# A two-routing mixture-of-experts kernel: w1's load and centering moved, square roots by Ln and Exp, logits carried in the rows

## The chip, the cores and the metric

One core of one Trainium2 chip. The metric is the device time of one execution in microseconds (us), lower is better. Engines are named as the profile names them: PE is TensorE (PEld its weight loads), DVE VectorE, ACT ScalarE, POOL GpSimd, SP SyncE. Each engine runs its own list of instructions in order; they meet only at semaphores.

## What is computed

x has 8 batches of 512 tokens of 128 features, so 4096 tokens. Three residual steps, each on a layer-normed x:

```python
x = x + 0.5 * _L0_ffn_ref(_layernorm(x), gate_w, w1, w2)
x = x + _L0_attn_ref(_layernorm(x), a_params, B_w, C_w, D)
x = x + 0.5 * _L0_ffn_ref(_layernorm(x), gate_w, w1, w2)

# _L0_ffn_ref: 8 experts, at most 160 tokens each
logits = tokens @ gate_w
probs = softmax(logits); expert_idx = argmax(probs)
mask1 = one_hot(expert_idx, 8); pos = cumsum(mask1, axis=0) - 1
sec_mask = mask1[:, :, None] * one_hot(pos, 160)      # later tokens are dropped
expert_input = einsum('tec,td->ecd', sec_mask, tokens)
h = relu(einsum('ecd,edf->ecf', expert_input, w1))    # 128 -> 512
expert_output = einsum('ecf,efd->ecd', h, w2)         # 512 -> 128
out = einsum('tec,ecd->td', probs[:, :, None] * sec_mask, expert_output)

# _L0_attn_ref: h_t = ifft(lambda * fft(h_{t-1})) + B u_t ;  y_t = C h_t + D * u_t
```

## The kernel before

The 8 experts have 8 x 160 = 1280 slots, which are 10 slot tiles of 128 (`NS`). A routing `n` (0 or 1) gives each kept token a slot, writes the token numbers to `tok`, and then on POOL's queue runs 10 indirect DMAs that gather the rows into `xg` (`gather`), and later 10 that scatter the new rows (`scatter`). The normalization of a gathered row is never done on the row. Its mean is taken out by centering the weights (w1 and the gate are multiplied by the `center` matrix in `center_w1`; PE writes PSUM, ACT copies it back in `copy_w1`), and 1/deviation goes into the row's final factor `gscale`, since relu commutes with a positive factor.

The work in time order:

1. Head (0 to about 31 us). SP issues the loads: x transposed, small weights, the first half of w1, four experts of w2, the second half of w1, the rest of w2, then a copy of x into `x1_scratch`. PE makes the gate logits; DVE marks the chosen expert (`rate`, `choose`), PE ranks the tokens (`rank`), DVE turns ranks to one-hot codes (`encode`, `encode_place`), PE places the token numbers (`place`), DVE writes `tok` (`index`). PE's written order is `center_w1(0,2)`, `rank`, `center_w1(2,4)`, 8 warm-up matmuls (`keep_warm`), `place`, `center_w1(4,8)`, 4 warm-ups, `slots(0)`.
2. First routing (`slots(0)`). Three lists, `pe_steps`, `dve_steps` and `act_steps`, written by hand and the same for both routings, give each engine its order. On PE `i` transposes a slot tile (waits for its gather), `l` makes a tile's 8 logits, `u` is an expert's first product (4 pieces, relu on ACT between), `d` its second (4 pieces), `o` transposes a tile of results back. On DVE `i` is the tile's mean and variance, `l` scales the logits and takes off the maximum, `f` ends the softmax and makes `gscale`, `d` copies an expert's result out of PSUM, `o` makes the new rows. On ACT `i` copies a transposed tile, `u` is relu, `g` is the deviation of all 10 tiles (Sqrt) and a dummy Exp that loads Exp's table, `e` the softmax's Exp.
3. Scatter, reload by batch, and the recurrence: 8 batches, one loop pass each, over ACT (`deviation`, `normalise`, `turned_part`, `copy_uT`), DVE (`stats`, `shift`, `turn_back`, `carry`, `turn_forth`, `add_back`, `gate_back`), POOL and PE. `gate_back` also makes the next routing's gate logits (`lgs`). In the last batches DVE already marks and ranks the first half of the second routing.
4. Rest of the second routing's numbering, stores of x to `out`, gathers from `out`, `slots(1)`, scatter into `out`.

In `slots`, what orders the engines around the change are these waits: PE's `u` of expert e waits until relu has read the PSUM banks of expert e-1, half by half (`h_sb`); PE's `o` of tile i waits for the copied results of all experts that the tile touches (`eo_sb`); PE's first `o` waits for the logits to be read.

Of the kernel before, what the change touches and what calls it, by code (L numbers as in the profile page):

```python
# [5 lines left out]
def macaron_moe_ssm_kernel(nc, x_in, x_turned, a_params, b_w, c_w, c_w_turned, d_skip, gate_w, w1, w2,  # L6
# [40 lines left out]
    with ctx:  # L47
# [48 lines left out]
        x2 = sb("x2", [P, NT, D])  # L96
# [26 lines left out]
        xg = sb("xg", [P, NS, D])  # L123
# [3 lines left out]
        gsd = sb("gsd", [P, NS])  # L127
        table_load = sb("table_load", [P, 2])
# [44 lines left out]
        x1_dram = nc.dram_tensor("x1_scratch", [T, D], F32, kind="Internal").ap()  # L173
        x_rows = x_in.rearrange("b s d -> (b s) d")
# [15 lines left out]
        d_scatter = sem("d_scatter")  # L190
        d_out = sem("d_out")
# [56 lines left out]
        def steps(text):  # L248
# [14 lines left out]
        @block.sync  # L263
        def _(sp):
            sp.dma_start(center[:, :], const_center).then_inc(d_center, 16)
            for b in range(NB):
                sp.dma_start(xt[:, b * SEQ:(b + 1) * SEQ], x_turned[:, b * SEQ:(b + 1) * SEQ]).then_inc(d_xt[b], 16)  # L267
            sp.dma_start(bw[:, :], b_w).then_inc(d_bw, 16)
            sp.dma_start(cw[:, :], c_w).then_inc(d_cw, 16)
            sp.dma_start(cwT[:, 0:D], c_w_turned).then_inc(d_cwT, 16)  # L270
            sp.dma_start(cl[:, :], const_late).then_inc(d_late, 16)
            for i in range(2):
                h = slice(i * E // 2, (i + 1) * E // 2)
                sp.dma_start(w1s[:, h, :], w1[h].rearrange("e d f -> d e f")).then_inc(d_w1[i], 16)
# [7 lines left out]
            for b in list(range(LAST - 1)) + [LAST, LAST - 1]:  # L282
                if b == LAST:
                    sp.wait_ge(x2_last, 1)
                else:
                    sp.wait_ge(x2_r, b + 1)
                sp.dma_start(tiles(out_rows, b), x2[:, b * TB:(b + 1) * TB, :]).then_inc(d_out, 16)
            sp.wait_ge(d_out, 16 * NB)
            sp.wait_ge(d_scatter, 16 * NS * 2)

        @block.gpsimd
        def _(pool):
# [26 lines left out]
            def gather(n):  # L319
                pool.wait_ge(pool_set, 3)  # L320
                if n == 1:
                    pool.wait_ge(row_sb, NS)
                    pool.wait_ge(d_out, 16 * NB)
                pool.wait_ge(indexed, n + 1)
                for j in range(NS):
                    pool.indirect_dma_start(xg[:, j, :], None, (x_rows, out_rows)[n],  # L326
                                            bass.IndirectOffsetOnAxis(ap=tok[:, j:j + 1], axis=0),
                                            bounds_check=T - 1, oob_is_err=False).then_inc(d_gather[j], 16)

            def scatter(n):  # L330
                if n == 0:
                    pool.wait_ge(d_fill, 16)
                for j in range(NS):
# [42 lines left out]
        def _(act):  # L376
# [5 lines left out]
            nc.scalar.activation(table_load[:, 0:1], eps[:, 0:1], ACT.Sqrt)  # L382
# [20 lines left out]
            def slots(n):  # L403
# [14 lines left out]
                for kind, i in act_steps:  # L418
                    if kind == "i":
                        slot_in(i)  # L420
                    elif kind == "g":
                        act.wait_ge(rated, n * NS + NS)
                        nc.scalar.activation(gsd[:, :], gmv[:, :, 1], ACT.Sqrt, bias=eps[:, 0:1]).then_inc(gsd_r, 1)
                        nc.scalar.activation(table_load[:, 1:2], eps[:, 0:1], ACT.Exp)
                    elif kind == "e":
                        act.wait_ge(lg_r, n + 1)
                        nc.scalar.activation(pe_[:, :, :], lg[:, :, :], ACT.Exp).then_inc(pe_r, 1)
                    else:
                        relu(i)
# [56 lines left out]
            nc.scalar.copy(x2[:, LAST * TB:NT, :].rearrange("p (h r) d -> p h r d", h=2), y_of(LAST)[:, :, :, 0:D])\  # L486
# [4 lines left out]
        def _(dve):  # L491
# [87 lines left out]
            def choose(n, k, t0, wd):  # L579
# [6 lines left out]
                return V.tensor_tensor(chosen[n][k][:, :, t0 - first:t0 - first + wd].rearrange("p e t -> p t e"),  # L586
                                       key[:, ts, :], top_key[:, ts].unsqueeze(2).broadcast_to([P, wd, E]), ALU.is_equal)

            def mark(n, k, parts=(True, True)):
# [12 lines left out]
                else:  # L602
                    wd = (b1 - b0) * TB
                    if parts[0]:
                        dve.wait_ge(y_read, b1)
                        link(rate(lgs[:, b0 * TB:b1 * TB, :].rearrange("p (b c) e -> p b c e", c=TB), b0 * TB, wd))
# [68 lines left out]
            def slots(n):  # L675
                def slot_in(j):
                    dve.wait_ge(d_gather[j], 16 * (n + 1))
                    link(V.bn_stats(gstat[:, j, :], xg[:, j, :]))  # L678
                    V.bn_aggr(gmv[:, j, :], gstat[:, j, :]).then_inc(rated, 1)

                def half_prob():

                    dve.wait_ge(gsd_r, n + 1)
                    link(V.reciprocal(grs[:, :], gsd[:, :]))
                    dve.wait_ge(slot_logits, n + 1)
                    link(V.tensor_tensor(lg[:, :, :], bank[2][:, 0:NS * E].rearrange("p (t e) -> p t e", e=E),
                                         grs[:, :].unsqueeze(2).broadcast_to([P, NS, E]), ALU.mult))
                    link(V.reduce_max(lgx[:, :], lg[:, :, :], axis=AX))
                    V.tensor_tensor(lg[:, :, :], lg[:, :, :], lgx[:, :].unsqueeze(2).broadcast_to([P, NS, E]),
                                    ALU.subtract).then_inc(lg_r, 1)  # L690

                def half_prob_end():
                    dve.wait_ge(pe_r, n + 1)
                    link(V.reduce_sum(psm[:, :], pe_[:, :, :], axis=AX))
                    link(V.reciprocal(prc[:, :], psm[:, :]))
                    link(V.scalar_tensor_tensor(gscale[:, :], grs[:, :], 0.5, prc[:, :], ALU.mult, ALU.mult))

                for kind, i in dve_steps:
                    if kind == "i":
                        slot_in(i)  # L700
                    elif kind == "l":
                        half_prob()
# [3 lines left out]
                    elif kind == "f":  # L706
                        half_prob_end()
# [5 lines left out]
                    else:  # L713
                        dve.wait_ge(row_ps, n * NS + i + 1)
                        V.scalar_tensor_tensor(xnew[:, i, :], bank[2 + i % 2][:, 0:P],  # L715
                                               gscale[:, i:i + 1], xg[:, i, :], ALU.mult, ALU.add).then_inc(row_sb, 1)
# [16 lines left out]
            def stats(b):  # L733
# [5 lines left out]
                if b >= 2:  # L739
                    dve.wait_ge(ssd_r, b - 1)  # L740
# [4 lines left out]
            def shift(b):  # L745

                dve.wait_ge(svar, b + 1)
                dve.wait_ge(ssd_r, b + 1)
# [4 lines left out]
                link(V.reciprocal(srs[:, b % 2, :], ssd[:, b % 4, :]))  # L753
# [38 lines left out]
            def gate_back(b):  # L792

                dve.wait_ge(y_ps, b + 1)
                part_of = lgu[:, :, :].rearrange("p (h r) e -> p h r e", h=2)
# [5 lines left out]
                V.tensor_tensor(lgs[:, b * TB:(b + 1) * TB, :].rearrange("p (h r) e -> p h r e", h=2),  # L801
                                y_of(b)[:, :, :, D:PITCH], part_of, ALU.add).then_inc(y_read, 1)

            def gate_first():

                dve.wait_ge(first_ps, 1)
                dve.wait_ge(y_read, LAST)
                link(V.tensor_tensor(lgu[:, :, :], first[:, 1, :, :],
                                     ssd[:, LAST % 4, :].unsqueeze(2).broadcast_to([P, TB, E]), ALU.mult))
                V.tensor_tensor(lgs[:, LAST * TB:NT, :], first[:, 0, :, :], lgu[:, :, :], ALU.add).then_inc(y_read, 1)  # L810
# [45 lines left out]
        def _(pe):  # L856
# [82 lines left out]
            def slots(n):  # L939
                for kind, i in pe_steps:  # L940
                    if kind == "x":
                        keep_warm(i)
                    elif kind == "i":
# [5 lines left out]
                        nc.tensor.transpose(bank[i % 2][:, 0:P], xg[:, i, :], ident)\  # L949
                            .then_inc(slotT_ps, 1)  # L950
                    elif kind == "l":
                        pe.wait_ge(slotT_sb, n * NS + i + 1)
                        pe.wait_ge(indexed, n + 1)
# [25 lines left out]
                    else:  # L979
                        pe.wait_ge(eo_sb, n * E + min(E, experts_before(i)))  # L980
                        if i == 0:
                            pe.wait_ge(lg_r, n + 1)
# [205 lines left out]
```

## Time and profile before

| | us |
|---|---|
| median of 3 runs | 154.5 |
| lowest, highest | 153.84, 155.39 |
| the profiled execution | 155.39 |
| its span, first to last instruction | 153.2 |
| PE busy in the span | 135.3 (88%) |
| mean granted TensorE clock | 0.956 |

The span is what the trace shows; 2.2 us of the profiled execution lie around it. Sums of trace durations are made against that execution, whose time is 0.9 us above the median of the runs.

### The profile page before, as it was taken

How to read it: one execution, taken by the hardware profiler on the slowest of the kernel's cores; microseconds unless marked ns; L12 is line 12 of the kernel's file. 1: busy time of each engine (PE TensorE's matmuls, PEld its weight loads, DVE VectorE, ACT ScalarE, POOL GpSimd, SP SyncE). 2: the span in 40 equal slices, each digit the busy share in tenths (PEclk: the TensorE clock that was granted, in tenths of full speed). 3: DMA queues.
4: the chain of work that ended last, by engine and by line, in shares of the span. 5: the costliest groups of instructions: out<-in, count | busy, mean ns of one | idle time of the engine just before them, and what ended most of it. 6: DMA issues, size and time to landing. Idle time of an engine off the chain costs nothing.

```text
span 153.2 us, 2526 instructions
## 1 busy us (share of the span) xinstructions
PE 135.3 (88%) x784; PEld 103.0 (67%) x784; DVE 88.6 (58%) x384; ACT 57.4 (37%) x141; POOL 54.3 (35%) x87
## 2 busy tenths in 40 slices
PE   5897999999999969579999999999979899999810
PEld 2324476368999946239888778878874399899700
DVE  1078796954446541276877978999882243554220
ACT  2513410444583406055564656451100145742200
POOL 3440000777205777101311221122002777027770
PEclk9999995599999999999999999999996999999995
DMA  4999999111100111690011011101011111001110
GB/s 121 282 357 386 369 486 415 39 51 51 34 0 17 58 51 54 199 327 28 0 68 45 23 73 68 70 1 68 4 68 68 51 51 51 21 0 51 54 51 17
DMA packets 11308, 16.21 MB, mean 106 GB/s; under 512 B 1664, under 2 KB 6272, under 8 KB 11264
## 3 DMA queue, kind: packets, MB, share of 16 engines
q1 hardware_dynamic: 9504, 13.11, 24.2%
q0 software_dynamic: 1280, 2.62, 5.5%
q10 hardware_dynamic: 512, 0.33, 0.9%
q8 instruction: 6, 0.10, 0.3%
q14 instruction: 6, 0.05, 0.1%
HBM read 12.65 MB, written 5.51 MB: 118 GB/s over the span
## 4 chain that ended last, share of the span: by engine, by line
PE 43%; issue 12%; DVE 11%; DMA 11%; POOL 10%; ACT 5%; SPq 4%; POOLq 1%; DVEq 0%
PE pair L965 9%; PE pair L976 7%; PE pair L907 7%; DMA w1s<-w 5%; POOL xg L326 4%; PE pair L1043 4%; ACT u L466 3%; SPq L267 2%; PE pair L934 2%; POOL out L335 2%; PE pair L863 2%; POOL x_scratch L335 2%; PE pair L1034 2%; DMA x<-x_scratch 2%; DVE sstat L737 2%
## 5 line engine op out<-in xcount | busy, mean ns | idle before, releaser
L863 PE MATMUL pair<-warm_in,ones_bf 128*128 128x512 bf16 x70 | 20.3, 437 | 3.3 <-DMA x<-x_scratch 1.7
L976 PE MATMUL pair<-hT,w2s 128*128 128x160 f32 x128 | 20.4, 302 | 0.2 <-ACT hT L414 0.2
L965 PE MATMUL pair<-xcT,w1s 128*128 128x160 f32 x128 | 20.5, 303 | 0.0
L414 ACT ACTIVATE hT<-pair 128x320 f32<-128x320 f32 x32 | 14.0, 438 | 15.2 <-PE pair L965 13.5
L965 PEld LDWEIGHTS pair<-xcT,w1s 128*128 128x128 f32 x128 | 18.0, 190 | 1.2 <-ACT xcT L406 0.8
L976 PEld LDWEIGHTS pair<-hT,w2s 128*128 128x128 f32 x128 | 17.9, 190 | 0.4 <-issue 0.2
L326 POOL DMA_INDIRECT xg<-x,tok x10 | 10.2, 1020 | 19.9 <-issue 19.9
L863 PEld LDWEIGHTS pair<-warm_in,ones_bf 128*128 128x128 bf16 x70 | 7.5, 112 | 13.1 <-issue 4.7
L326 POOL DMA_INDIRECT xg<-out,tok x10 | 10.1, 1012 | 13.6 <-DVE tok L671 10.8
L678 DVE BATCH_NORM_STATS2 gstat<-xg 128x6 f32<-128x128 f32 x20 | 5.8, 290 | 14.2 <-DMA xg<-out,tok 10.3
L335 POOL DMA_INDIRECT x_scratch<-xnew,tok x10 | 9.9, 993 | 10.8 <-DVE xnew L715 9.0
L335 POOL DMA_INDIRECT out<-xnew,tok x10 | 9.9, 990 | 9.4 <-DVE xnew L715 7.2
L356 POOL TENSOR_TENSOR vb<-vq,st 128x128 f32<-128x128 f32 x8 | 3.7, 458 | 25.9 <-ACT vq L446 25.9
L466 ACT ACTIVATE u<-x,snb,srs 128x128 f32<-128x128 f32 x28 | 11.6, 482 | 0.7 <-DVE snb L754 0.5
L406 ACT COPY xcT<-pair 128x128 f32<-128x128 f32 x20 | 5.3, 264 | 15.9 <-PE pair L949 15.8
L907 PE MATMUL pair<-w1s,center 128*128 128x512 f32 x16 | 10.5, 806 | 0.2 <-DMA w1s<-w 0.2
L705 DVE COPY eoT<-pair 128x160 f32<-128x160 f32 x16 | 5.1, 318 | 8.2 <-PE pair L976 8.2
L715 DVE SCALAR_TENSOR_TENSOR xnew<-pair,gscale,xg 128x128 f32<-128x128 f32 x20 | 6.4, 347 | 5.9 <-PE pair L985 5.9
L1043 PE MATMUL pair<-uT,vt 128*128 128x128 f32 x64 | 8.5, 276 | 0.9 <-ACT uT L453 0.9
L737 DVE BATCH_NORM_STATS2 sstat<-x 128x6 f32<-128x128 f32 x32 | 6.9, 278 | 3.8 <-DMA x<-x_scratch 3.8
L398 ACT COPY w1s<-pair 128x512 f32<-128x512 f32 x8 | 4.7, 586 | 11.6 <-PE pair L907 11.6
L1077 PE MATMUL pair<-gt,state 128*128 128x272 f32 x32 | 8.8, 396 | 0.0
(181 smaller groups left out, 245.0 us busy)
## 6 DMA issues: line engine op xcount, KB each, us to landing
xt<-x_turned SPq DMA_DIRECT2D x8, 256.0 KB, 5.9
w1s<-w SPq DMA_DIRECT2D x2, 1024.0 KB, 7.4
w2s<-w SPq DMA_DIRECT2D x8, 256.0 KB, 6.7
x<-x_scratch SPq DMA_DIRECT2D x8, 256.0 KB, 4.3
out<-x SPq DMA_DIRECT2D x8, 256.0 KB, 2.0
ce<-const_early ACTq DMA_DIRECT2D x1, 318.0 KB, 4.7
cl<-const_late SPq DMA_DIRECT2D x1, 256.0 KB, 5.5
xg<-x,tok POOLq DMA_INDIRECT x10, 2.5
```

Source lines behind the costliest of these rows:

```text
L326: pool.indirect_dma_start(xg[:, j, :], None, (x_rows, out_rows)[n], bass.IndirectOffsetOnAxis(ap=tok[:, j:j + 1], axis=0), bounds_check=T ...
L335: pool.indirect_dma_start((x1_dram, out_rows)[n], bass.IndirectOffsetOnAxis(ap=tok[:, j:j + 1], axis=0), xnew[:, j, :], None, bounds_check ...
L414: nc.scalar.activation(hT[:, e % 2, half * HC:(half + 1) * HC, :], bank[4 + half][:, 0:HC * CAP] .rearrange("p (c s) -> p c s", c=HC), ACT ...
L466: ins = nc.scalar.activation(u[:, b % 2, c, :], x1[:, b * TB + c, :], ACT.Identity, bias=snb[:, b % 2, c:c + 1], scale=srs[:, b % 2, c:c + 1])
L715: V.scalar_tensor_tensor(xnew[:, i, :], bank[2 + i % 2][:, 0:P], gscale[:, i:i + 1], xg[:, i, :], ALU.mult, ALU.add).then_inc(row_sb, 1)
L737: ins = V.bn_stats(sstat[:, b % 2, c, :], x1[:, b * TB + c, :])
L863: M(bank[to][:, :], ones_bf[:, :], warm_in[:, :], start=True, stop=True)
L907: M(bank[e % 2][:, :], center[:, :], w1s[:, e, :], start=True, stop=True).then_inc(w1c_ps, 1)
L965: ins = M(bank[4 + half][:, c * CAP:(c + 1) * CAP], w1s[:, i, ch * P:(ch + 1) * P], xcT[:, i * CAP:(i + 1) * CAP], start=True, stop=True)
L976: ins = M(bank[6 + i % 2][:, 0:CAP], w2s[:, i, c, :], hT[:, i % 2, c, :], start=(c == 0), stop=(c == FC - 1))
L1043: ins = M(bank[5][:, 0:NG], vt[:, TB - 1 - c, :], uT[:, b % 2, c * P:(c + 1) * P], start=(c == 0), stop=(c == TB - 1))
L1077: ins = M(y[:, h, E:E + 2 * PITCH], state[:, b % 2, :], gt[:, 2 * h:2 * h + 2, :].rearrange("p r c -> p (r c)"), start=False, stop=True, s ...
```

## The change

1. Head. Both halves of w1 are loaded before w2. PE's order becomes `center_w1(0,2)`, `rank`, `center_w1(2,6)`, `place`, `center_w1(6,8)`, 4 warm-ups; the 8 warm-ups are gone.
2. Roots. 1/deviation was Sqrt on ACT and reciprocal on DVE; it is now Exp(-0.5 * Ln(v + eps)), two ACT instructions with a wait between. In the recurrence a third, Exp(0.5 * Ln), makes the deviation that `gate_back` needs. One table set is loaded at the start; the Sqrt and the dummy Exp that loaded tables are gone, and so are the reciprocals.
3. Logits carried. `x2` has rows of 136 (128 features, 8 gate logits). Each batch is stored twice: whole rows to a new `x2_scratch`, and the 128 features to `out`. The second gathers read `x2_scratch` (544 bytes a row) and wait for its stores; the second scatter waits for the stores to `out`. `slots(1)` has no `l` on PE.
4. Steps. Each routing has lists of its own. In the second the softmax is done in two groups of 5 tiles.
5. `choose` writes `chosen` in its own order and reads `key` transposed, where before it wrote transposed.

```diff
-        pe_steps = steps("i0 x1 i1 x2 u0 i2 l0 l1 d0 i3 u1 i4 u2 i5 d1 i6 l2 l3 i7 l4 l5 u3 i8 l6 l7 i9 l8 l9 d2 "
-                         "u4 o0 o1 d3 u5 o2 o3 d4 o4 u6 o5 d5 u7 o6 d6 o7 d7 o8 o9")
-
-        dve_steps = steps("i0 i1 i2 i3 i4 d0 i5 i6 i7 i8 d1 i9 l0 d2 f0 o0 o1 d3 p5 "
-                          "o2 o3 d4 p6 o4 o5 d5 o6 d6 o7 d7 o8 o9")
-
-        act_steps = steps("i0 i1 u0 i2 i3 u1 i4 u2 i5 i6 i7 u3 i8 i9 g0 e0 u4 u5 u6 u7")
+        GROUPS = [[(0, NS)], [(0, NS // 2), (NS // 2, NS)]]
...
+        pe_steps = [steps("i0 x1 i1 x2 u0 i2 l0 l1 d0 i3 u1 i4 u2 i5 d1 i6 l2 l3 i7 l4 l5 i8 l6 l7 "
+                         "i9 l8 l9 u3 d2 o0 o1 u4 d3 u5 o2 o3 d4 o4 u6 o5 d5 u7 o6 d6 o7 d7 o8 o9"),
+                    steps("i0 x1 i1 x2 u0 i2 u1 i3 d0 i4 u2 i5 d1 o0 i6 u3 o1 d2 i7 "
+                         "u4 o2 d3 i8 u5 o3 o4 d4 i9 u6 o5 d5 u7 o6 d6 o7 d7 o8 o9")]
+
+        dve_steps = [steps("i0 i1 i2 i3 i4 d0 i5 i6 i7 i8 d1 i9 l0 f0 d2 o0 "
+                         "o1 d3 p5 o2 o3 d4 p6 o4 o5 d5 o6 d6 o7 d7 o8 o9"),
+                    steps("i0 i1 i2 i3 i4 d0 l0 i5 f0 d1 i6 o0 i7 o1 d2 i8 "
+                         "o2 i9 d3 l1 o3 o4 f1 d4 o5 d5 o6 d6 o7 d7 o8 o9")]
+
+        act_steps = [steps("i0 i1 u0 i2 i3 u1 i4 u2 i5 i6 "
+                         "i7 i8 i9 g0 u3 e0 u4 u5 u6 u7"),
+                    steps("i0 i1 u0 i2 u1 i3 i4 g0 u2 i5 e0 "
+                         "i6 u3 i7 u4 i8 i9 g1 u5 e1 u6 u7")]
...
                 sp.dma_start(w1s[:, h, :], w1[h].rearrange("e d f -> d e f")).then_inc(d_w1[i], 16)
+            for i in range(2):
                 for e in range(i * E // 2, (i + 1) * E // 2):
...
+            def store_rows(b):
+                sp.wait_ge(y_read, b + 1)
                 if b == LAST:
                     sp.wait_ge(x2_last, 1)
                 else:
                     sp.wait_ge(x2_r, b + 1)
-                sp.dma_start(tiles(out_rows, b), x2[:, b * TB:(b + 1) * TB, :]).then_inc(d_out, 16)
+                sp.dma_start(tiles(x2_dram, b), x2[:, b * TB:(b + 1) * TB, :]).then_inc(d_rows, 16)
+
+            def store_out(b):
+                sp.dma_start(tiles(out_rows, b), x2[:, b * TB:(b + 1) * TB, 0:D]).then_inc(d_out, 16)
+
+            for b in range(LAST - 1):
+                store_rows(b)
+                store_out(b)
+            store_rows(LAST)
+            store_rows(LAST - 1)
+            store_out(LAST - 1)
+            store_out(LAST)
...
                     elif kind == "g":
-                        act.wait_ge(rated, n * NS + NS)
-                        nc.scalar.activation(gsd[:, :], gmv[:, :, 1], ACT.Sqrt, bias=eps[:, 0:1]).then_inc(gsd_r, 1)
-                        nc.scalar.activation(table_load[:, 1:2], eps[:, 0:1], ACT.Exp)
+                        g0, g1 = GROUPS[n][i]
+                        act.wait_ge(rated, n * NS + g1)
+                        nc.scalar.activation(gln[:, g0:g1], gmv[:, g0:g1, 1], ACT.Ln, bias=eps[:, 0:1]).then_inc(gln_r, 1)
+                        act.wait_ge(gln_r, group(n, i) + 1)
+                        nc.scalar.activation(grs[:, g0:g1], gln[:, g0:g1], ACT.Exp, scale=-0.5).then_inc(grs_r, 1)
...
             def deviation(b):
                 act.wait_ge(svar, b + 1)
+                nc.scalar.activation(sln[:, b % 2, :], smv[:, b % 2, :, 1], ACT.Ln, bias=eps[:, 0:1]).then_inc(sln_r, 1)
+                act.wait_ge(sln_r, b + 1)
+                if 2 <= b < 4:
+                    act.wait_ge(u_half, b - 1)
+                nc.scalar.activation(srs[:, b % 2, :], sln[:, b % 2, :], ACT.Exp, scale=-0.5).then_inc(srs_r, 1)
                 if b >= 4:
                     act.wait_ge(y_read, b - 3)
-                nc.scalar.activation(ssd[:, b % 4, :], smv[:, b % 2, :, 1], ACT.Sqrt, bias=eps[:, 0:1]).then_inc(ssd_r, 1)
+                nc.scalar.activation(ssd[:, b % 4, :], sln[:, b % 2, :], ACT.Exp, scale=0.5).then_inc(ssd_r, 1)
...
-                return V.tensor_tensor(chosen[n][k][:, :, t0 - first:t0 - first + wd].rearrange("p e t -> p t e"),
-                                       key[:, ts, :], top_key[:, ts].unsqueeze(2).broadcast_to([P, wd, E]), ALU.is_equal)
+                return V.tensor_tensor(chosen[n][k][:, :, t0 - first:t0 - first + wd],
+                                       key[:, ts, :].rearrange("p t e -> p e t"),
+                                       top_key[:, ts].unsqueeze(1).broadcast_to([P, E, wd]), ALU.is_equal)
...
             center_w1(0, 2)
             rank(0, 0)
-            center_w1(2, E // 2)
+            center_w1(2, E - 2)
+            place(0, 0)
+            center_w1(E - 2, E)
             pe.wait_ge(gg_sb, 1)
-            keep_warm(8, 4)
-            place(0, 0)
-            center_w1(E // 2, E)
             keep_warm(4, 4)
             slots(0)
```

## Rows read from the trace of the kernel before

**Rows 1.** The page, parts 1 and 2: busy time; granted clock and GB/s in 40 slices of 3.8 us

```profile
PE 135.3 (88%) x784; PEld 103.0 (67%) x784; DVE 88.6 (58%) x384; ACT 57.4 (37%) x141; POOL 54.3 (35%) x87
...
PEclk9999995599999999999999999999996999999995
...
GB/s 121 282 357 386 369 486 415 39 51 51 34 0 17 58 51 54 199 327 28 0 68 45 23 73 68 70 1 68 4 68 68 51 51 51 21 0 51 54 51 17
```

**Rows 2.** Chain that ended last, the head: start us, us, engine, tile, line

```profile
7.58 7.49 DMA w1s<-w
...
17.48 1.72 PE pair L907 x4
19.20 1.73 PE pair L863 x8
20.93 3.63 PE pair L934 x32
24.55 6.59 PE pair L907 x8
```

**Rows 3.** Timeline, first routing: start us, us, engine, line, tiles, count [idle before <-releaser]

```profile
26.53 1.20 POOL L326 DMA_INDIRECT xg<-x,tok  x1 [17.17 <-issue]
...
41.01 0.29 DVE L678 BATCH_NORM_STATS2 gstat<-xg 128x6 f32<-128x128 f32 x1 [0.64 <-DMA xg<-x,tok]
...
43.29 1.28 ACT L424 ACT_TABLE_LOAD   x1
...
43.36 1.33 PE L976 MATMUL pair<-hT,w2s 128*128 128x160 f32 x8
```

**Rows 4.** Timeline, the start of the recurrence

```profile
65.47 0.30 ACT L459 ACTIVATE ssd<-smv,eps 128x4 f32<-128x4 f32 x1 [4.53 <-DVE smv L742]
...
65.87 0.18 DVE L753 RECIPROCAL srs<-ssd 128x4 f32<-128x4 f32 x1 [0.43 <-ACT ssd L459]
...
68.11 0.30 ACT L459 ACTIVATE ssd<-smv,eps 128x4 f32<-128x4 f32 x1 [0.96 <-DVE smv L742]
68.32 0.57 ACT L453 COPY uT<-pair 128x512 f32<-128x512 f32 x1
```

**Rows 5.** Timeline of ScalarE, one batch of the recurrence

```profile
83.85 0.26 ACT L445 COPY vq<-pair 64x128 f32<-64x128 f32 x1 [1.28 <-PE pair L1043]
```

**Rows 6.** Chain and timeline, between the recurrence and the second gathers

```profile
107.22 0.42 PE pair L1101 x2
...
109.34 0.71 DVE chosen L586
...
110.56 0.10 PEld L919 LDWEIGHTS pair<-counted,ones_bf 128*128 128x128 bf16 x1 [0.29 <-DVE counted L614]
...
114.58 1.98 DMA out<-x
```

**Rows 7.** Timeline and chain, second routing

```profile
122.12 1.35 PE L965 MATMUL pair<-xcT,w1s 128*128 128x160 f32 x8
...
123.84 0.26 ACT L406 COPY xcT<-pair 128x128 f32<-128x128 f32 x1
...
131.25 0.51 PE L954 MATMUL pair<-gate_c,xcT 128*128 128x8 f32 x4
...
132.40 0.31 ACT L423 ACTIVATE gsd<-gmv,eps 128x10 f32<-128x10 f32 x1
...
134.69 0.22 DVE L695 RECIPROCAL prob_rc<-prob_sum 128x10 f32<-128x10 f32 x1
...
136.53 1.09 PE pair L965 x8
137.62 0.22 PE pair L985 x2
...
139.96 0.27 PE L985 MATMUL pair<-ce,eoT 128*128 128x128 f32 x1
...
147.38 0.98 POOL L335 DMA_INDIRECT out<-xnew,tok  x1 [0.68 <-DVE xnew L715]
```

More of the change, by code:

```diff
@@ L190, in macaron_moe_ssm_kernel @@
         d_scatter = sem("d_scatter")
+        d_rows = sem("d_rows")
         d_out = sem("d_out")
@@ L332, in scatter @@
                     pool.wait_ge(d_fill, 16)
+                else:
+                    pool.wait_ge(d_out, 16 * NB)
                 for j in range(NS):
@@ L381, in _ @@
             act.wait_ge(eps_set, 1)
-            nc.scalar.activation(table_load[:, 0:1], eps[:, 0:1], ACT.Sqrt)
+            nc.scalar.preload_act_table_set("natural_log_exp_and_others")
             act.wait_ge(d_early, 16)
@@ L416, in relu @@
                                              .rearrange("p (c s) -> p c s", c=HC), ACT.Relu).then_inc(h_sb, 1)
-                for kind, i in act_steps:
+                for kind, i in act_steps[n]:
                     if kind == "i":
@@ L421, in slots @@
                     elif kind == "g":
-                        act.wait_ge(rated, n * NS + NS)
-                        nc.scalar.activation(gsd[:, :], gmv[:, :, 1], ACT.Sqrt, bias=eps[:, 0:1]).then_inc(gsd_r, 1)
-                        nc.scalar.activation(table_load[:, 1:2], eps[:, 0:1], ACT.Exp)
+                        g0, g1 = GROUPS[n][i]
[3 more added lines that the diff above has]
+                        nc.scalar.activation(grs[:, g0:g1], gln[:, g0:g1], ACT.Exp, scale=-0.5).then_inc(grs_r, 1)
                     elif kind == "e":
-                        act.wait_ge(lg_r, n + 1)
-                        nc.scalar.activation(pe_[:, :, :], lg[:, :, :], ACT.Exp).then_inc(pe_r, 1)
+                        g0, g1 = GROUPS[n][i]
+                        act.wait_ge(lg_r, group(n, i) + 1)
+                        nc.scalar.activation(pe_[:, g0:g1, :], lg[:, g0:g1, :], ACT.Exp).then_inc(pe_r, 1)
                     else:
@@ L485, in _ @@
             act.wait_ge(x2_ps, 1)
-            nc.scalar.copy(x2[:, LAST * TB:NT, :].rearrange("p (h r) d -> p h r d", h=2), y_of(LAST)[:, :, :, 0:D])\
+            nc.scalar.copy(x2[:, LAST * TB:NT, 0:D].rearrange("p (h r) d -> p h r d", h=2), y_of(LAST)[:, :, :, 0:D])\
                 .then_inc(x2_last, 1)
@@ L677, in slot_in @@
                     dve.wait_ge(d_gather[j], 16 * (n + 1))
-                    link(V.bn_stats(gstat[:, j, :], xg[:, j, :]))
+                    link(V.bn_stats(gstat[:, j, :], xg[:, j, 0:D]))
                     V.bn_aggr(gmv[:, j, :], gstat[:, j, :]).then_inc(rated, 1)
[L681 to L689, printed above, removed]
-                                    ALU.subtract).then_inc(lg_r, 1)
@@ L692, in half_prob_end, with half_prob @@
[L692 to L698, printed above, removed]
+                def half_prob(i):
+                    g0, g1 = GROUPS[n][i]
+                    dve.wait_ge(grs_r, group(n, i) + 1)
+                    if n == 0:
+                        dve.wait_ge(slot_logits, 1)
+                        raw = bank[2][:, g0 * E:g1 * E].rearrange("p (t e) -> p t e", e=E)
+                    else:
+                        raw = xg[:, g0:g1, D:PITCH]
+                    link(V.tensor_tensor(lg[:, g0:g1, :], raw,
+                                         grs[:, g0:g1].unsqueeze(2).broadcast_to([P, g1 - g0, E]), ALU.mult))
+                    link(V.reduce_max(lgx[:, g0:g1], lg[:, g0:g1, :], axis=AX))
+                    V.tensor_tensor(lg[:, g0:g1, :], lg[:, g0:g1, :],
+                                    lgx[:, g0:g1].unsqueeze(2).broadcast_to([P, g1 - g0, E]),
+                                    ALU.subtract).then_inc(lg_r, 1)
@@ new lines, in half_prob_end @@
+                def half_prob_end(i):
+                    g0, g1 = GROUPS[n][i]
+                    dve.wait_ge(pe_r, group(n, i) + 1)
+                    link(V.reduce_sum(psm[:, g0:g1], pe_[:, g0:g1, :], axis=AX))
+                    link(V.reciprocal(prc[:, g0:g1], psm[:, g0:g1]))
+                    link(V.scalar_tensor_tensor(gscale[:, g0:g1], grs[:, g0:g1], 0.5, prc[:, g0:g1],
+                                                ALU.mult, ALU.mult))
+                for kind, i in dve_steps[n]:
@@ L939, in slots @@
             def slots(n):
-                for kind, i in pe_steps:
+                for kind, i in pe_steps[n]:
                     if kind == "x":
@@ L948, in slots @@
                             pe.wait_ge(w1c_sb, E)
-                        nc.tensor.transpose(bank[i % 2][:, 0:P], xg[:, i, :], ident)\
+                        nc.tensor.transpose(bank[i % 2][:, 0:P], xg[:, i, 0:D], ident)\
                             .then_inc(slotT_ps, 1)
                     elif kind == "l":
-                        pe.wait_ge(slotT_sb, n * NS + i + 1)
-                        pe.wait_ge(indexed, n + 1)
+                        pe.wait_ge(slotT_sb, i + 1)
+                        pe.wait_ge(indexed, 1)
                         ins = M(bank[2][:, i * E:(i + 1) * E], xcT[:, i * P:(i + 1) * P], gate_c[:, 0:E],
@@ L980, in slots @@
                         pe.wait_ge(eo_sb, n * E + min(E, experts_before(i)))
-                        if i == 0:
-                            pe.wait_ge(lg_r, n + 1)
+                        if i == 0 and n == 0:
+                            pe.wait_ge(lg_r, 1)
                         if i >= 2:
```

42 lines of the change are left out of this document (22 added, 20 removed).

## Prediction, made before the changed kernel was run

> **What bounds the kernel now.** Read the page first: PE is busy 88% of the span, more than any other engine, and its granted clock is at the lower of its two levels (1.2 GHz) in two stretches only [rows 1]. A share says nothing of waits, so next comes the chain that ended last. In the head it runs w1's first half (lands at 15.07), centering, the 8 warm-ups, `place`, centering at the low clock until 31.14 [rows 2]. The timeline shows two clocks ticking beside each other in a routing. POOL issues ten gathers from 26.53 and the last one lands at 41.0, whatever PE does; PE is dense and reaches `d2` at 43.36 [rows 3]. In the second routing PE is dense too and the last scatters wait for the last new rows: POOL idles 0.68 for xnew before 147.38 [rows 7]. So a gain has to move PE's tail or the start of the gathers. The recurrence is a loop over ACT and PE, where a delay at the start is carried through all batches.
>
> **The change part by part.**
>
> *Head.* The 8 warm-ups took 1.73; two experts' centering is four passes, 1.72 [rows 2]. They fit the same hole, so `place` starts at 20.9 as before, if the second half of w1 is there at 19.2. It is now issued right behind the first, which landed at 15.07 after 7.49 in the queue. At the 369 to 386 GB/s of those slices [rows 1] its 1.05 MB take 2.8 more: 17.9. Cover 1.3. Thus `tok` and the gathers do not move (0 to +0.2; the faster `choose` gives nothing here, as `rank` starts at 17.0 behind centering that waits for w1). After `place` two experts instead of four are left at the low clock, half of 6.59 [rows 2], so PE is free 3.3 earlier. That meets gathers which have not landed: most of it becomes waiting.
>
> *First routing.* What counts is the PE work behind the last gather, 41.0. Its transpose, the copy on ACT and its two logits products take 0.9, then `u3` 1.09 [rows 7]; `d2` starts at 43.0 instead of 43.36. Then `o0 o1` come before `u4`, 0.22 that was in the stretch before anyhow. DVE and ACT (Ln, Exp, three small DVE steps until 43.1) are done before `o0` at 44.1, and the table load of 1.28 [rows 3] lay in a hole of ACT. Term: -0.4. Bounds: 0 if PE is held up somewhere before, -0.7 if all of the idle before 41 were of use.
>
> *The Trainium skill against the row.* The page "ScalarE: Activation LUTs", section "What ACT_TABLE_LOAD costs", adds a drain of 1.38 to the load. The trace shows the load alone: the next ACTIVATE begins at its end. By the page the removal would give up to 0.7 more where relu of `u4` follows; by the trace it gives 0, and the sum uses the trace.
>
> *Start of the recurrence.* For batch 0 the Sqrt (0.30) and reciprocal (0.18, 0.10 after it) [rows 4] become Ln 0.30, a wait of ACT for itself, Exp 0.2 to 0.25 and the hop to DVE. No row shows ACT waiting for its own result; the nearest is the hop ACT to DVE, 0.10, below it nothing. Net +0.15. Batch 1 costs more: `deviation(1)` stands on ACT ahead of `copy_uT(0)`, which PE needs. There 0.30 at 68.11 delays the copy to 68.32 [rows 4]; now Ln, wait, Exp, Exp stand there, 0.3 + 0.1 + 0.2 + 0.1 of overlap-free time, so +0.4. Term: +0.55 (0.3 to 0.9). PE is dense after that, so nothing takes it back. In later batches ACT idles 1.28 before `turned_part` [rows 5] and the two added Exps (0.5) lie there; the price without that cover would be 0.5 a batch. The dropped reciprocal shortens DVE, which is not what ends the wait there.
>
> *Between recurrence and gathers.* `chosen` takes 0.71 [rows 6] where the operations around it of the same size take 0.3. A strided read instead of a strided write: between 0 and -0.45, I take -0.35. It occurs on the last chain once and in a batch before, where it removes a backlog of DVE. But PE sets limits: the product that waits for the state can come only 0.19 earlier than 107.22, and `rank` waited only 0.29 for DVE [rows 6], since `add_rows` stands before it. Term: -0.3 (0 to -0.6). The stores of rows now carry 6% more and land as the last store to `out` did, 1.98 after 114.58 [rows 6]; the stores to `out` come behind them and are not waited for until the scatter.
>
> *Second routing.* Gone are ten pairs of logits products, four matmuls 0.51, so 2.6 in all [rows 7]. Against this, `u1` now waits for tile 2, whose copy stands on ACT behind relu of `u0` and ends at 124.1 [rows 7]: 0.8 idle that `l` and `d0` filled. Times as in before's trace, the shift left out: `u0` 122.12, `u1` 124.16, then dense (1.09 an expert product, 0.11 a transpose [rows 7]): `d0` 125.4, `u2` 126.6, `d1` 127.8, `u3` 129.1, `d2` 130.3, `u4` 131.5, `d3` 132.7, `u5` 133.9, where it was 136.4. So 2.5 ahead. Here the lists cross. ACT has `i8 i9 g1 u5`: relu of `u5` stands behind the copy of tile 9 and the second group's roots. PE has `u5 o3 o4 d4 i9 u6`: tile 9, landed long before, is transposed only after `d4`, at 136.3. So ACT copies at 136.6, Ln 136.8 (0.31 [rows 7]), Exp until 137.35, relu until 138.1, and `u6` waits for banks until 137.8: 1.4 lost. DVE stands at `l1` for the same roots, ahead of `o3 o4 f1 d4`: three steps of 0.2 to 0.25 [rows 7] until 138.1, two rows until 138.75, `f1` until 139.4, `d4` 139.75. `o5` needs that copy: 139.8, against 139.96 [rows 7]. From there both orders are the same. Term: -0.15 (-0.5 to +0.4).
>
> *Sum.* -0.4 + 0.55 - 0.3 - 0.15 = -0.3. The profiled execution (155.39) would be 155.1; against the median of the runs, 0.9 lower, 154.2.
>
> **The rivals.**
>
> A, no crossing: the roots of group 1 come early enough, or relu of `u5` is not held up. Then the 2.5 ahead at `u5` mostly stays (2.0 after the waits near the end): 154.2 - 2.0 = 152.2. For it: no row shows the new order. Against: the waits are written in the lists.
>
> B, slower: the clock falls in the pause before gather 9. In before it fell during `place`, matmuls of few columns, and stayed low for 6.9 and later for 3.6. Now PE has only logits products (8 columns) and pauses from 38.1 to 41.0. Low for one such stretch, `u3`, `d2` and a third product double: +1.1 each, less what DVE hides; +2.2: 156.4. It decides if the clock is below full at 41 to 44. The Trainium skill, "TensorE: Matmul & The Clock Gate", says that the clock follows how busy PE has recently been. By that rule this pause is the weak spot; `place` in rows 1 agrees, but other pauses of 2 us before the recurrence did not bring it down.
>
> C, slower: w1's halves share the queue and the first lands late, say by 2. Then `rank` and all gathers come 2 later: 156.2. Against: bytes landed in order of issue up to 15.
>
> D, the change does what it says nowhere on the path: 154.5, inside my own case.
>
> **How the numbers follow.** My case 0.60 with its own range 153.3 to 155.3 (bounds of the terms -1.2 and +1.1); A 0.18; B 0.10; C 0.05; 0.07 for ACT's waits far above 0.1 each, or something unseen. The range 152.3 to 155.9 leaves out about half of A and most of B and C. One per cent, 1.55, is what a measurement of this kernel can tell. Faster: A and a little of my case, 0.24. Slower: B, C, the rest, 0.14. Same: 0.62.
>
> **What would show it.** `place` at 20.9 and the first gather at 26.5; `d2` at 43.0 with clock 1.00; `copy_uT(0)` some 0.5 later behind its turn; no table load after the first; ACT's relu of `u5` 3 after `u5`, PE idle more than 1 before `u6` and again before `o5`; DVE's `l1` ending some 2 after `d3`. It is wrong if `u6` starts without a pause, if PE's clock is low after 31, or if Ln and Exp are more than 0.2 apart.

## The result, and the profile after

| | before | changed |
|---|---|---|
| median of 14 executions, us | 154.31 | 156.54 |
| lowest, highest | 153.62, 155.39 | 154.62, 158.27 |
| ratio to before | | 1.0089 (0.0040 to either side: 1.0049 to 1.0129) |
| the profiled execution, its span | 155.39, 153.2 | 158.02, 156.0 |

The forecast was 154.2 in 152.3 to 155.9. The kernel became slower, 0.9% by the ratio, which leaves out executions more than 1.5% above the fastest of the same kernel, here the whole third group; the median over all of them is 1.4% higher. The 14 executions of the changed kernel do not scatter, they stand in three groups: five at 154.6 to 155.0, five at 156.5 to 156.6, four at 157.8 to 158.3. The profiled one is of the third.

The clock line of its page, to be held against that of [rows 1]:

```profile
PEclk9999996999858999999999999999995699999985
```

Each digit is a fortieth of the span, 3.9 us. Before's line has its low digits in the head, at about 116 us and in the last slice, which the prediction passed over, and none between the first tile of a routing and its last product. The changed kernel has a new low place in slices 11 to 13, the middle of the first routing. Its windows (from:to, length, busy of PE, PEld, DVE, ACT, POOL, granted clock, DMA share, GB/s) date it:

```profile
37.00:41.00 4.00, 3.19 (x27) 3.01 (x25) 1.64 (x7) 1.66 (x6) 2.00 (x2) 1.00 0.17 49
41.00:42.00 1.00, 0.64 (x4) 0.55 (x5) 0.48 (x2) 0.47 (x2) 0.00 (x0) 0.73 0.00 0
42.00:44.00 2.00, 2.00 (x8) 2.00 (x9) 0.72 (x3) 0.49 (x2) 0.00 (x0) 0.50 0.00 0
44.00:48.00 4.00, 4.00 (x17) 3.96 (x17) 1.46 (x6) 0.76 (x3) 0.00 (x0) 0.50 0.00 0
```

The chain that ended last, in the same place (`i9`'s copy, the last two logits products, `u3`, `d2`, `o0 o1`, `u4`):

```profile
41.51 0.28 ACT xcT L435
41.82 0.60 PE pair L1000 x2
42.42 2.33 PE pair L1011 x8
44.75 2.13 PE pair L1022 x8
46.89 0.43 PE pair L1031 x2
47.31 1.62 PE pair L1011 x8
```

An expert's product takes 2.33 where it takes 1.09 at the upper level [rows 7]. Added up over half-microsecond windows, the low stretches of this execution last 3.4, 6.8 and 6.8 us: in the head, from 41.3, and from 116.7 (covered mostly by warm-ups, as in before). A further one runs from about 151 to the end, as in every profile here. Everything behind the first routing comes late by it and by `u3`'s place: the last scatter of the first routing is issued 3 us later than in the profiled kernel before.

**Where the time went, stage by stage.** Three marks stand in every trace: the first `stats` of the recurrence, the first gather of the second routing, the next-to-last scatter.

| profile of | start to `stats` | to the second gathers | to the scatter |
|---|---|---|---|
| before [rows 4, 6, 7 lie in it] | 64.15 | 53.38 | 29.85 |
| before, another execution (b0) | 62.50 | 53.37 | 29.93 |
| changed | 67.17 | 53.40 | 29.54 |
| a1, `u3` back | 62.91 | 53.42 | 29.52 |
| a3, and uncrossed | 62.78 | 53.40 | 27.52 |

All of the loss is ahead of the recurrence. Behind it the forecast had +0.55 - 0.3 - 0.15 = +0.1; measured is -0.3 against the profiled kernel before and -0.4 against b0.

### The profile page after: what moved, and what is told of

The parts are those of the page before. It is cut to its first block, busy times and chain, and to the rows that moved or that the text cites. A ratio compares the mean times of both kernels' runs of the same rounds, so it can differ in the third digit from the quotient of the medians.

```text
span 156.0 us, 2492 instructions
## 1 busy us (share of the span) xinstructions
PE 134.5 (86%) x756; PEld 102.6 (66%) x756; DVE 86.0 (55%) x380; ACT 56.1 (36%) x156; POOL 54.4 (35%) x87
## 4 chain that ended last, share of the span: by engine, by line
PE 55%; DMA 10%; issue 9%; ACT 8%; DVE 7%; POOL 6%; POOLq 1%; SPq 0%; DVEq 0%
PE pair L1022 10%; PE pair L1011 10%; ACT u L503 5%; PE pair L1088 5%; POOL xg L353 5%; PE pair L932 4%; PE pair L953 4%; PE pair L1079 3%; DMA xt<-x_turned 3%; PE pair L1110 2%; PE pair L1112 2%; PE pair L980 2%; PE pair L1031 2%; PE pair L1122 2%; DMA x<-x_scratch 2%
## 5 line engine op out<-in xcount | busy, mean ns | idle before, releaser
L1011 PE MATMUL pair<-xcT,w1s 128*128 128x160 f32 x128 | 22.3, 321 | 1.8 <-ACT hT L443 1.2
L909 PE MATMUL pair<-warm_in,ones_bf 128*128 128x512 bf16 x62 | 19.1, 458 | 3.4 <-DMA x<-x_scratch 1.8
L1011 PEld LDWEIGHTS pair<-xcT,w1s 128*128 128x128 f32 x128 | 19.6, 205 | 3.3 <-ACT xcT L435 3.1
L1022 PE MATMUL pair<-hT,w2s 128*128 128x160 f32 x128 | 21.2, 311 | 0.2 <-ACT hT L443 0.2
L1022 PEld LDWEIGHTS pair<-hT,w2s 128*128 128x128 f32 x128 | 19.0, 199 | 0.2 <-issue 0.2
L909 PEld LDWEIGHTS pair<-warm_in,ones_bf 128*128 128x128 bf16 x62 | 7.0, 118 | 12.7 <-issue 5.4
L353 POOL DMA_INDIRECT xg<-x_scratch,tok x10 | 10.1, 1008 | 13.6 <-DMA x_scratch<-x 10.8
L953 PE MATMUL pair<-w1s,center 128*128 128x512 f32 x16 | 9.3, 714 | 0.1
L1088 PEld LDWEIGHTS pair<-uT,vt 128*128 128x128 f32 x64 | 7.8, 191 | 1.5 <-ACT uT L485 1.5
```

The source lines that it names most:

```text
L353: pool.indirect_dma_start((xg[:, j, 0:D], xg[:, j, :])[n], None, (x_rows, x2_dram)[n], bass.IndirectOffsetOnAxis(ap=tok[:, j:j + 1], axis= ...
L909: M(bank[to][:, :], ones_bf[:, :], warm_in[:, :], start=True, stop=True)
L953: M(bank[e % 2][:, :], center[:, :], w1s[:, e, :], start=True, stop=True).then_inc(w1c_ps, 1)
L1011: ins = M(bank[4 + half][:, c * CAP:(c + 1) * CAP], w1s[:, i, ch * P:(ch + 1) * P], xcT[:, i * CAP:(i + 1) * CAP], start=True, stop=True)
L1022: ins = M(bank[6 + i % 2][:, 0:CAP], w2s[:, i, c, :], hT[:, i % 2, c, :], start=(c == 0), stop=(c == FC - 1))
L1088: ins = M(bank[5][:, 0:NG], vt[:, TB - 1 - c, :], uT[:, b % 2, c * P:(c + 1) * P], start=(c == 0), stop=(c == TB - 1))
```

## The experiments

**a4, the changed kernel again, beside the others on one chip.** No edit.

> The changed kernel unchanged, on the same chip and in the same rounds as the three others. Theory clock: times again in groups near 154.8, 156.5 and 158.1, with a low clock from 41 on for none, one or two stretches of 3.4 us; the rival, one fixed cost, would give one group.

Measured: median 157.23 of 10, from 154.34 to 158.22; 154.3, 155.1, then 156.0 to 156.9, then five at 157.5 to 158.2. The groups are there again, with less clear gaps. Its profile (156.92) has a low clock for 3.4 us from 42, one stretch instead of two, and there `u3` takes 2.33 and `d2` only 1.39. One stretch in a run of the middle group, two in one of the upper: that fits groups that differ by the number of low stretches in the first routing. It rests on these two profiles: none was taken in the lowest group, and the mean clock of the whole span separates the upper group (0.928 to 0.938) but not the lower two (0.957 to 0.965 against 0.955 to 0.957 in the first 14), for the stretches elsewhere count in it too. One fixed cost is out.

**a1, `u3` back before `i8`.** On the changed kernel (the step lists shortened to the stretch that differs, here and below):

```diff
-  PE  ... i7 l4 l5 i8 l6 l7 i9 l8 l9 u3 d2 o0 o1
+  PE  ... i7 l4 l5 u3 i8 l6 l7 i9 l8 l9 d2 o0 o1
-  ACT ... i7 i8 i9 g0 u3 e0
+  ACT ... i7 u3 i8 i9 g0 e0
```

> The changed kernel with one thing undone in the first routing: u3 goes back to its place before i8 (PE) and relu of u3 back before tile 8's copy (ACT). Theory clock: the 1.1 us of full-width matmuls then lie in the pause before the last two gathers, the granted clock stays 1.00 from 33 to 60, no execution falls into the groups at 156.5 and 158; median 153.5 to 154.3, ratio to the kernel before 0.995 to 1.00. Rival (the clock falls for what happened in the head: two experts centered at the low clock, warm-ups gone): the low stretch at 41 to 48 stays and the median stays near 156.5. Rival (the 1.3 us of PE stall in the second routing are the loss): the median moves by 0.2 at most.

Measured: 153.69 median (153.47 to 154.61, 12 executions), ratio 0.9973 (0.9952 to 0.9993). One group. The same windows as above, and from the chain `d2`:

```profile
37.00:41.00 4.00, 4.00 (x35) 4.00 (x33) 1.64 (x7) 2.11 (x7) 2.00 (x2) 1.00 0.17 49
42.00:44.00 2.00, 2.00 (x16) 1.94 (x17) 1.19 (x6) 0.48 (x2) 0.00 (x0) 1.00 0.00 0
```

```profile
42.23 1.19 PE pair L1022 x8
```

PE is busy 4.00 of 4.00 instead of 3.19, and twice as many matmuls fit into 42 to 44. This move alone is worth 3.5 between the medians of a4 and a1, and 1.2 between a1's median and that of the lowest group of the first 14 (154.90). The rival in the head is out, for here the head is the changed one, and its low stretch in this profile was even the longer sort (6.8 us, 23.6 to 30.5).

**a2, warm-ups in the pause.** Three warm-up matmuls ahead of `i8` and of `i9`, in PSUM bank 3; `u3` stays late.

```diff
+                    elif kind == "y":
+                        keep_warm(i, 3)
-  PE  ... l4 l5 i8 l6 l7 i9 l8 l9 u3 d2
+  PE  ... l4 l5 y3 i8 l6 l7 y3 i9 l8 l9 u3 d2
```

> The changed kernel with its new order, but three warm-up matmuls of 512 columns (0.65 us) ahead of i8 and three ahead of i9 in the first routing, in a free PSUM bank; PE would otherwise wait 0.36 and 0.59 for the gathers, so they cost about 0.1 each at most. Theory clock: if it is the emptiness of that stretch and not where u3 stands, the clock stays 1.00 and the median is 153.8 to 154.8. If the clock still falls, the cause is not the pause.

Measured: 154.85 (154.80 to 155.54, 5 executions), ratio 1.0051 (1.0038 to 1.0064). No groups, no low clock between 33 and 114 in the profile. So it is what PE leaves empty in the pause that brings the clock down, and not the place of `u3` as such. But it does not reach a1, for two reasons the timeline shows:

```profile
41.31 0.81 PE L909 MATMUL pair<-warm_in,ones_bf 128*128 128x512 bf16 x3
41.96 0.27 PE L997 MATMUL pair<-ce,xg 128*128 128x128 f32 x1
...
42.83 1.33 PE L1013 MATMUL pair<-xcT,w1s 128*128 128x160 f32 x8
44.00 1.25 PE L1024 MATMUL pair<-hT,w2s 128*128 128x160 f32 x8
```

The warm-ups hold up tile 9 until 41.96 (41.14 in the changed kernel), 0.8, more than the 0.1 expected, because here PE had come later into the pause: the head's low stretch fell at 29 to 33. And `u3`, 1.2, still stands behind the last gather: `d2` at 44.0 against 42.1. This profile is of the slowest of the five, 0.6 above the next; how the two costs divide in the others is not shown.

**b6, the lists alone.** The kernel before, its own head and roots, with the changed lists in the first routing only.

> The kernel before with the changed lists in the first routing alone (u3 behind the last gather), head as before. Theory clock says that the pause must be long: PE starts the routing some 1.5 later here, so gather 8 and 9 meet it with less idle; the clock falls seldom, and putting u3 behind the last gather costs 0.3 to 1.0. If the low stretch at 41 comes here in most executions too, u3's place alone is the cause and the head has no part in it: then +1.5 to +3.5.

Measured: 156.24 median of 12, in groups again: five at 154.7 to 155.3, five at 156.0 to 156.8, two at 158.6 and 158.7; ratio 1.0096 (1.0059 to 1.0134), about the changed kernel's 1.0089. My theory, that the earlier head was needed for the pause, fell; its rival holds. That the clock makes these groups too is not shown by a trace; the mean granted clock of the two slowest is 0.939 and 0.928, as in the changed kernel's upper group. The profiled execution (155.30, lowest group) is the counterpart of the profiled kernel before: the low stretch in the head is the long one in both, 6.8 us, PE is late, and nothing falls in the routing.

```profile
41.51 0.90 PE L960 MATMUL pair<-gate_c,xcT 128*128 128x8 f32 x4
42.26 1.33 PE L971 MATMUL pair<-xcT,w1s 128*128 128x160 f32 x8
43.43 1.25 PE L982 MATMUL pair<-hT,w2s 128*128 128x160 f32 x8
...
64.09 0.87 DVE L743 BATCH_NORM_STATS2 sstat<-x 128x6 f32<-128x128 f32 x4 [3.71 <-DMA x<-x_scratch]
```

`d2` stands at 43.43 against 43.36 [rows 3], the first `stats` at 64.09 against 64.15. Where PE is late there is no pause (it is busy 3.90 of the 4.00 from 38 to 42, with the same transposes and 8-column products), and moving `u3` costs nothing and gains nothing. Why most executions have the pause is in b0, next.

**b0, the kernel before once more.** One execution, 153.80.

> The kernel before once more, for a profile of another execution. The execution whose rows stand ahead of the prediction took 155.39, 1.2 above the median of 14. Theory: the excess lies in the head, where the clock was at its lower level for 6.9 us, two stretches of 3.4; an execution of 154.0 has it low for one stretch there, and d2 in the first routing starts 0.5 to 1.3 earlier than 43.36.

The chain, centering in the head and `d2` in the routing:

```profile
24.21 5.33 PE pair L907 x8
...
39.35 1.20 PE pair L965 x8
...
41.90 1.19 PE pair L976 x8
```

Centering takes 5.33, not 6.59 [rows 2], since the clock is low for 3.4 us there instead of 6.8, and `d2` stands at 41.9, in the timeline at 41.75 and not at 43.36 [rows 3]: 1.6 earlier, a little more than the 0.5 to 1.3 expected. The execution whose rows I worked from is the unusual one: 155.39, when 12 of the 14 executions took under 154.7. In an execution like b0 PE reaches the last gathers early with the old head too, `u3` (39.35 here) is what fills the pause, and taking it out leaves the pause empty whatever the head does. That this is the usual case is read from the times; the trace is one.

**b5, the head alone.** On the kernel before, with its lists:

```diff
-            center_w1(2, E // 2)
+            center_w1(2, E - 2)
+            place(0, 0)
+            center_w1(E - 2, E)
             pe.wait_ge(gg_sb, 1)
-            keep_warm(8, 4)
-            place(0, 0)
-            center_w1(E // 2, E)
             keep_warm(4, 4)
```

and both halves of w1 loaded ahead of w2.

> The kernel before with the head's part alone: w1 whole ahead of w2, experts 2 to 5 centered before place, 6 and 7 after, no 8 warm-ups; u3 stays before i8. Theory clock: u3 fills the pause that the earlier PE makes, the clock stays 1.00 after 31 and d2 starts about 1.0 earlier than in the profiled kernel before: 0.3 to 1.0 us faster, one group of times. Rival (the head's part alone brings the clock down later): groups at +2.

Measured: 154.32 (153.84 to 154.80, 12), ratio 0.9996 (0.9973 to 1.0018). No gain in the median, the expected 0.3 to 1.0 did not come: the gathers start at 26.3 in it as they do without it (26.19 in b0), and in an execution like b0 PE was not late. The profile (154.76) misses another part of the expectation: the clock is low from 29.5 to 33, behind 31, where b0 has it low from 24.5 to 28.5.

```profile
42.61 1.33 PE L977 MATMUL pair<-hT,w2s 128*128 128x160 f32 x8
...
63.52 0.87 DVE L738 BATCH_NORM_STATS2 sstat<-x 128x6 f32<-128x128 f32 x4 [3.88 <-DMA x<-x_scratch]
```

So here `d2` is 0.9 and the first `stats` 1.0 later than in b0: the new head has a late case of its own. What it may change is the spread: no execution above 154.8, where of 29 beside it with the kernel before five took 155.1 to 155.6 (and three far longer, 196 to 461, with a mean clock of 0.66 or less, which nothing here explains).

**b1, the roots alone.** The kernel before with Ln and Exp for Sqrt and reciprocal, one table load.

> The kernel before with the roots by Ln and Exp alone, one table load in all. In the changed kernel 5.15 us lay between the first batch's data and its first product with the recurrence's table, against 4.79, and Exp follows Ln by 0.02: so +0.3 to +0.4 here, 0 to -0.1 from the reciprocals: ratio 1.000 to 1.004. Rival (table loads of 1.28 were on the path in the routings): faster by 0.5 or more.

Measured: 154.14 (153.70 to 155.42, 12), ratio 1.0006 (0.9973 to 1.0039), no difference that the times can tell. The trace can tell: from `stats` to the second gathers 53.73 against 53.37 in b0, so +0.36, and all of it ahead of the recurrence's first product (b0, then b1), which waits for the copy 1.23 instead of 0.89.

```profile
67.29 1.16 PE L1043 MATMUL pair<-uT,vt 128*128 128x128 f32 x8 [0.89 <-ACT uT L453]
```

```profile
67.69 1.16 PE L1049 MATMUL pair<-uT,vt 128*128 128x128 f32 x8 [1.23 <-ACT uT L454]
```

The other two stretches hardly differ: 62.54 against 62.50 to `stats`, 29.83 against 29.93 from the second gathers to the scatter. So the removed table loads gave 0.1 at most.

**a3, the second routing uncrossed.** On a1, PE transposes tile 9 right behind tile 8:

```diff
-  PE  ... u4 o2 d3 i8 u5 o3 o4 d4 i9 u6 o5 d5
+  PE  ... u4 o2 d3 i8 i9 u5 o3 o4 d4 u6 o5 d5
```

> As a1_u3_early and in the second routing tile 9 is transposed right after tile 8, ahead of u5, instead of after d4. Theory crossing: u6 starts without a pause, o5 no longer waits for the copy of expert 4's result, the last new rows come 2.0 us earlier than in a1_u3_early: median 151.5 to 152.3, ratio to before 0.98 to 0.99. Rival (gathers or ScalarE bind there anyway): gain under 0.5.

Measured: 151.88 median of 4 (151.43 to 152.05 and one 154.33), ratio 0.9858 (0.9838 to 0.9878); last stage 27.52 instead of 29.52. First the changed kernel, then a3; both timelines start at tile 9's transpose:

```profile
139.46 0.27 PE L995 MATMUL pair<-ce,xg 128*128 128x128 f32 x1
...
139.77 0.27 ACT L435 COPY xcT<-pair 128x128 f32<-128x128 f32 x1 [2.24 <-PE pair L995]
139.93 0.30 ACT L453 ACTIVATE gln<-gmv,eps 128x5 f32<-128x5 f32 x1
140.26 0.21 ACT L455 ACTIVATE grs<-gln 128x5 f32<-128x5 f32 x1
...
140.50 0.20 DVE L728 TENSOR_TENSOR lg<-xg,grs 128x40 f32<-128x40 f32 x1 [3.02 <-ACT grs L455]
...
140.94 1.32 PE L1011 MATMUL pair<-xcT,w1s 128*128 128x160 f32 x8 [1.21 <-ACT hT L443]
...
142.63 0.33 PE L1031 MATMUL pair<-ce,eoT 128*128 128x128 f32 x1 [0.36 <-DVE eoT L750]
```

```profile
132.58 0.38 PE L995 MATMUL pair<-ce,xg 128*128 128x128 f32 x2
...
132.79 1.25 PE L1011 MATMUL pair<-xcT,w1s 128*128 128x160 f32 x8
...
133.21 0.31 ACT L453 ACTIVATE gln<-gmv,eps 128x5 f32<-128x5 f32 x1
133.55 0.21 ACT L455 ACTIVATE grs<-gln 128x5 f32<-128x5 f32 x1
...
134.10 1.25 PE L1022 MATMUL pair<-hT,w2s 128*128 128x160 f32 x8
...
135.19 1.25 PE L1011 MATMUL pair<-xcT,w1s 128*128 128x160 f32 x8
...
136.28 0.27 PE L1031 MATMUL pair<-ce,eoT 128*128 128x128 f32 x1
```

In the first ACT sits idle 2.24 and DVE 3.02 for a tile that has been in SBUF for 4 us, and PE then pays 1.21 at `u6`. In the second `u5`, `d4`, `u6` and `o5` (`o3 o4`, left out, lie behind `u5`) follow each other without a gap on PE. The two waits were the crossing of the lists and nothing else.

**c1, the copy ahead of the deviation.** On a3:

```diff
             deviation(0)
             normalise(0)
-            deviation(1)
             copy_uT(0)
+            deviation(1)
```

> As a3_u3_uncrossed, and at the start of the recurrence ACT copies the first batch's turned rows (copy_uT(0)) before it makes the second batch's deviation, so that Ln and two Exps no longer stand ahead of that copy. Theory: the copy starts 0.3 to 0.5 earlier, and since the recurrence is a fixed loop all of it arrives at the end: 0.3 to 0.5 faster than a3_u3_uncrossed, 151.4 to 151.6. Rival: the second batch's rows then come late for their turn and PE waits there instead: no gain, or up to 0.3 lost.

Measured: 151.37 (150.71 to 151.40, 6), ratio 0.9806 (0.9774 to 0.9837).

```profile
66.96 0.58 ACT L485 COPY uT<-pair 128x512 f32<-128x512 f32 x1 [0.92 <-PE pair L1079]
67.44 0.30 ACT L489 ACTIVATE sln<-smv,eps 128x4 f32<-128x4 f32 x1
67.60 1.16 PE L1088 MATMUL pair<-uT,vt 128*128 128x128 f32 x8 [0.68 <-ACT uT L485]
```

From `stats` (63.00) to the first product 4.60, to the second gathers 53.03; in a3 5.14 and 53.40. So 0.54 at the start, of which 0.37 arrive at the gathers, and not all of it as expected. The difference of the medians, 0.5, is between runs on two chips; the trace's 0.37 is the safer number.

**c2, the old head under it.** c1 with the head of the kernel before.

> As c1_uT_first but with the head of the kernel before: w2's first half loaded between the halves of w1, 8 warm-ups, four experts centered after place. Theory: the head's part gains only where the low clock in the head lasts two stretches (6.8 us) instead of one, where PE is then late by 1.3; with one stretch it gains nothing. So the median is 0 to 0.3 above c1_uT_first and the slowest executions are 1.0 to 1.5 above.

Measured: 151.52 median of 6 (151.11 to 152.72 and one 160.87), ratio 0.9838 (0.9794 to 0.9883), 0.15 above c1: not to be told apart. The 160.87 has a mean clock of 0.831 and no profile; it stays unexplained. With b5, the head's part is worth about nothing in the median; that it saves the executions where the clock stays low for long fits b5, c2 and the a1 profile (6.8 us low in the head, the first `stats` at 62.91 all the same), and is not shown by a count large enough.

## Why the prediction was wrong, and where it was right

- **The step that failed is the price of `u3` in the term "first routing": 1.09, at the full clock, behind the last gather, with the pause ahead of it costing nothing.** I had set `d2` at 43.0 "with clock 1.00". In the changed kernel's profile the clock is at 0.50 from 42 on, `u3` takes 2.33, `d2` starts at 44.75, and the sign that I had named, a low clock after 31, is there. Rival B had named the mechanism, the place (the pause before gather 9, logits products of 8 columns) and the price (up to 2.2 for one stretch), and got 0.10. By the times it came in 9 of 14 executions, in four of them for two stretches; from group to group a stretch cost 1.6. a1, a2 and a4 show it: same head, same roots, and the groups go when the pause is filled. B's 156.4 meets the middle group partly by luck: 2.2 was too much for a stretch, and the group without one stands at 154.9, 0.7 above my forecast.
- **What I weighed against B was that pauses of 2 us before the recurrence had left the clock alone [rows 1].** The last one there had 3.6 us of warm-ups in front, this one has none. Ahead of the fall PE was busy 3.19 of 4.00; in a1 and a2 it was 4.00 and 3.93, and there the clock stays. The Trainium skill, "TensorE: Matmul & The Clock Gate", section "What's actually happening", says that the clock is set by how busy PE has recently been; the comparison with a1 and a2 agrees, but the busy time of the profile does not decide by itself. The same execution has a stretch with less of it and the full clock:

```profile
57.00:61.00 4.00, 2.57 (x17) 2.01 (x17) 1.61 (x5) 0.00 (x0) 2.41 (x4) 1.00 0.15 50
```

What sets the two places apart, and why five of the 14 executions escaped, the runs do not show.
- **The same term was made against the wrong execution.** 43.36 for `d2` is of one with the long low stretch in the head, and there moving `u3` changes nothing (b6's profile); b0 has 41.75. Where PE is early, `u3` behind the last gather costs even without a low clock: the lowest group of the changed kernel stands 1.2 above a1, a2 1.16 above it (in part by its warm-ups), the lowest group of b6 0.5 to 1.0 above before. A profile of an execution 0.9 above the median was a warning; I took the 0.9 off at the end, as an offset, instead of asking in which stage it lay.
- **The rest adds up.** a1, the change without this move, is 0.4 faster than before by the medians; the terms below measured +0.36, -0.3 and -0.4. My own range did not add up: the bounds of the terms give -1.5 and +1.3, so 153.0 to 155.8 and not 153.3 to 155.3. It would not have held 156.5 either way.
- **Head.** Right: `place` at 21.03, first gather at 26.63, second half of w1 in time (so rival C did not come), `chosen` without effect there. PE is free earlier where the clock allows it, and nothing came from it in the median.
- **Start of the recurrence, +0.55.** Inside its bounds of 0.3 to 0.9, the size too large: +0.36 in b1. I allowed 0.1 for ACT's wait for itself; Exp starts 0.02 to 0.03 after Ln ends.

```profile
68.49 0.30 ACT L489 ACTIVATE sln<-smv,eps 128x4 f32<-128x4 f32 x1 [5.91 <-DVE smv L787]
68.82 0.21 ACT L493 ACTIVATE srs<-sln 128x4 f32<-128x4 f32 x1
68.93 0.19 ACT L496 ACTIVATE ssd<-sln 128x4 f32<-128x4 f32 x1
```

- **Between recurrence and gathers, -0.3.** Right: 53.73 in b1, which has the roots alone, against 53.40 to 53.42 with the whole change. `chosen` takes 0.39 instead of 0.71 [rows 6], which is as much; no run has it alone:

```profile
112.38 0.39 DVE L623 TENSOR_TENSOR chosen<-key,top_key 128x128 bf16<-128x128 bf16 x1
```

- **Second routing, -0.15.** Right in mechanism: `u6` waited 1.2, `o5` 0.36 after it, and a3 takes exactly these away. Size -0.3 against the profiled kernel before, -0.4 against b0 (29.93 to 29.54), inside its bounds. Rival A's 2.0 is what a3 gained; it was no way the change could go, since the lists fix it.
- **Table loads.** As the trace had it: the load at 43.29 [rows 3] begins 0.02 after the instruction before it, takes 1.28, and the next one starts 0.01 behind it; removing the loads gave 0.1 at most in the second routing (b1). The drain of 1.38 that the Trainium skill, "ScalarE: Activation LUTs", section "What ACT_TABLE_LOAD costs", adds is not seen, nor the gain of up to 0.7 that was estimated from it.

## What to carry to other kernels

Before leaning on one profile, compare its time with the median and find the stage that holds the difference; times in groups instead of a scatter were here the sign of a clock that falls in some executions. Full-width matmuls that could be done early belong into PE's pauses, not behind them: behind, they are paid once as work and, where the clock has fallen in the pause, once more. When an order is written by hand for several engines, walk every cross-engine pair (here `i9`: PE after `d4`, ACT before `u5`): one word out of place cost 2.0 us of a routing and hid most of what carrying the logits had saved.

## What the runs showed of the hardware that was not expected

Away from the end of the span, the low clock came in stretches of one size or double it: 3.4 us (all in b0, b1, b5, a3, a4 and c1) or 6.8 (at least one in before, changed, a1, a2, b6 and c2). In the same place of the same kernel it was the one in one execution and the other in the next: in the head 6.8 in before and 3.4 in b0, in the first routing 6.8 in changed and 3.4 in a4. And the clock fell behind a stretch in which PE was busy 3.19 of 4.00, while it stayed full in one of 2.57 of 4.00. ACT waiting for its own last result costs next to nothing, 0.02 to 0.03. A DVE comparison of 128 16-bit elements a partition that writes with a stride takes 0.71, with the stride on the read side 0.39.
